# A four-layer graph network on eight cores: the opening's edge constant, bias rows and first features are done elsewhere

**Trace summary.** How to read it: one execution, slowest core, us unless ns; L and a number is a source line. 1 busy time by engine, 2 the same in 40 slices (tenths; PEclk the granted TensorE clock), 3 DMA queues, 4 the chain that set the end, 5 groups by cost and what they waited for, 6 DMA issues and landing times.

```text
span 295.9 us, 4747 instructions; the slowest of 8 cores (295.0 to 295.9 us)
## 1 busy us (share of the span) xinstructions
PE 284.8 (96%) x1678; PEld 251.3 (85%) x1678; DVE 193.4 (65%) x547; ACT 134.4 (45%) x289; POOL 91.0 (31%) x97
## 2 busy tenths in 40 slices
PE   8599999999999999999999999999999999999991
PEld 6389888888888888888888888898989898899991
DVE  5894777668677654766761343774658687777664
ACT  3651413333334636544432247456355645366573
POOL 5850021022121249744810036440104040311102
PEclk9999999999999999999999999999999999999997
DMA  7999998600400500413441000000000000001122
GB/s 157 324 329 162 208 160 197 209 2 27 116 0 2 142 3 0 142 39 106 143 101 43 0 0 2 0 3 0 0 2 0 3 0 2 0 0 38 72 74 106
DMA packets 14336, 21.57 MB, mean 73 GB/s; under 512 B 3557, under 2 KB 4325, under 8 KB 14312
## 3 DMA queue, kind: packets, MB, share of 16 engines
q1 hardware_dynamic: 14016, 21.14, 26.7%
q10 hardware_dynamic: 296, 0.11, 0.2%
HBM read 18.89 MB, written 2.10 MB: 71 GB/s over the span
## 4 chain that ended last, share of the span: by engine, by line
PE 93%; DVE 2%; DMA 2%; ACT 1%; issue 1%; SPq 0%
PE bank L462 61%; PE bank L677 8%; PE bank L576 7%; PE bank L477 5%; PE bank L652 4%; PE bank L456 2%; PE bank L699 2%; DMA xT_raw<-in_xT_dram 2%; DVE w_hop_k L1131 1%; PE bank L750 1%; PE bank L541 1%; DVE featT L1131 1%; DVE xs L1411 0%; PE bank L745 0%; ACT xs L857 0%
## 5 line engine op out<-in xcount | busy, mean ns | idle before, releaser
L462 PE MATMUL bank<-w_hop_q_v_qk,featT 128*128 128x320 f32 (+1 forms) x288 | 57.3, 345 | 0.0
L462 PEld LDWEIGHTS bank<-w_hop_q_v_qk,featT 128*128 128x128 f32 x288 | 45.4, 188 | 3.7
L462 PE MATMUL bank<-w_hop_edge_gcn,featT 128*128 128x256 f32 (+2 forms) x288 | 48.0, 321 | 0.0
L394 POOL TENSOR_TENSOR cols<-cols 128x1 f32<-128x1 f32 x32 | 18.0, 563 | 95.9 <-DVE cols L1151 89.9
L462 PE MATMUL bank<-w_gcn_v,featT 128*128 128x512 f32 x192 | 47.4, 396 | 0.0
L462 PEld LDWEIGHTS bank<-w_hop_edge_gcn,featT 128*128 128x128 f32 x288 | 41.6, 190 | 3.8
L462 PEld LDWEIGHTS bank<-w_gcn_v,featT 128*128 128x128 f32 x192 | 35.1, 188 | 6.8
L1131 DVE TENSOR_TENSOR featT<-bank,featT 128x512 fp32r<-128x512 f32 x32 | 22.0, 687 | 28.5 <-ACT featT L840 28.3
L840 ACT ACTIVATE nodes<-bank 128x512 fp32r<-128x512 f32 (+1 forms) x25 | 14.5, 579 | 44.3 <-DVE cols L1181 17.0
L857 ACT ACTIVATE xs<-xs,cols 128x512 f32<-128x512 f32 (+1 forms) x32 | 25.1, 800 | 19.5 <-DVE cols L1156 19.5
L462 PE MATMUL bank<-w_hop_k,featT 128*128 128x512 f32 x96 | 24.2, 397 | 3.1 <-DVE featT L1131 2.3
(11 more groups left out here) (138 smaller groups left out, 438.2 us busy)
## 6 DMA issues: line engine op xcount, KB each, us to landing
raw<-in_L_gnn_Wk_dram SPq DMA_DIRECT2D x12, 256.0 KB, 7.5
raw<-in_L_gnn_W_dram SPq DMA_DIRECT2D x12, 256.0 KB, 5.4
xT_raw<-in_xT_dram SPq DMA_DIRECT2D x8, 256.0 KB, 8.8
xs<-in_x_dram SPq DMA_DIRECT2D x8, 256.0 KB, 8.8
out_dram<-xs SPq DMA_DIRECT2D x7, 256.0 KB, 2.0
raw<-in_L_gnn_Wv_dram SPq DMA_DIRECT2D x4, 256.0 KB, 7.0
raw<-in_L_gnn_Wq_w_dram SPq DMA_DIRECT2D x4, 256.0 KB, 4.5
raw<-in_L_gnn_Wk_w_dram SPq DMA_DIRECT2D x4, 256.0 KB, 4.2
```

The lines of the kernel that those rows point to most:

```text
L394: nc.gpsimd.tensor_tensor(rstd[layer][p], var_eps[layer][p], minus_half, ALU.pow) \
L462: last = mm(dst, featT[:, f % IN_FLIGHT, a, c, :], w[:, b, c, cols], start=c == 0 and i == 0, stop=stop and c == C - 1 and i == 2)
```

**Timings so far.**

| | us |
|---|---|
| median of 3 runs | 298.91 (298.81 to 319.63) |
| the profiled execution | 297.7 |
| its span, first to last instruction, slowest core | 295.9 |
| spans of the eight cores | 295.0 to 295.9 |
| busy: PE / DVE / ACT / POOL | 284.8 / 193.4 / 134.4 / 91.0 |

**Reference program.**

```python
def _L0_gnn_ref(X, A, Wv, bv, aw, ab, Wk, bk):
    d = Wv.shape[1]                                   # 512
    Xw = X @ Wv + bv
    sj = Xw @ aw[:d, 0]
    si = Xw @ aw[d:, 0]
    e = leaky_relu(sj[:, None, :] + si[:, :, None] + ab[0], 0.2)
    alpha = A * exp(e)
    transition = alpha / (sum(alpha, -1) + 1e-12)
    H, Xk = 0, X
    for k in range(3):
        H = H + Xk @ Wk[k] + bk[k]
        Xk = transition @ Xk
    return relu(H)
# layer 1: three graph convolutions; layer 2: attention masked by adj;
# layer 3: w = softmax(sum(q k^T * adj)), output w * v
x = layernorm(x + layer(x, adj, ...))                 # four times
```

**Change tried.** GpSimd's four row steps ahead of its low halves go. The edge constant: aw and bv are loaded by SyncE over eight partitions of 128 values, VectorE multiplies and sums them per partition, ab stands in a ninth row, and a product with ones over nine rows on TensorE, behind chunk 2 of hop 1, puts the sum on all partitions; ScalarE copies it out ahead of its copies of hop 2. The hop biases are loaded over four partitions and added by GpSimd behind its first chunk of hop 2; four broadcasts replace one, and stand behind the adjacency loads. Pair 1's features are split in a first chunk and the rest. In the last layer one weight broadcast moves from before `first3(0)` to its middle.

```diff
@@ SyncE
             for c in range(1, C):
                 load_chunk(HOP0, c)
+            sp.dma_start(edge_vectors[:, 0, :], aw0.rearrange("(q n) b -> q (n b)", n=P)).then_inc(s["rows_loaded"], 16)
+            for a in range(2):
+                sp.dma_start(edge_vectors[a * C:(a + 1) * C, 1, :], bv0.rearrange("(q n) -> q n", n=P)) \
+                    .then_inc(s["rows_loaded"], 16)
+            sp.dma_start(sums[2 * C:2 * C + 1, 1:2], ab0.rearrange("(a n) -> a n", a=1)).then_inc(s["rows_loaded"], 16)
             for c in range(C):
                 load_chunk(HOP1, c)
                 load_chunk(EDGE, c)
             load(HOP2)
+            sp.dma_start(hop_row[:], bk0.rearrange("k (q n) -> q k n", n=P)).then_inc(s["hop_row_loaded"], 16)
...
             load(GCN1)
-            sp.wait_ge(s["pool_rows"], HOP_BIAS_ROW)
-            sp.dma_start(bias_hop[:], hop_row[0:1, 0:1, :].broadcast_to([1, P, D])).then_inc(s["hop_bias_loaded"], 16)
             load_xT(4)
             load_x(1)
             sp.wait_ge(s["pool_const"], 3)
             for g in HALVES:
                 sp.dma_start(adjT[g, :, g], adj_turned[g]).then_inc(s["adjT_loaded"], 16)
+            sp.wait_ge(s["pool_rows"], HOP_BIAS_ROW)
+            for q in range(C):
+                sp.dma_start(bias_hop[:, q * P:(q + 1) * P], hop_row[q:q + 1, 0:1, :].broadcast_to([1, P, P])) \
+                    .then_inc(s["hop_bias_loaded"], 16)
@@ GpSimd
-            product = rw_partial[0:1, :]
-            pool.wait_ge(s["aw_loaded"], 16)
-            link(nc.gpsimd.tensor_tensor(product, edge_rows[0:1, 0:D], edge_rows[0:1, D:], ALU.add))
-            pool.wait_ge(s["rows_loaded"], 16 * 3)
-            link(nc.gpsimd.tensor_tensor(product, product, edge_bias_row[0:1, 0:D], ALU.mult))
-            link(nc.gpsimd.tensor_tensor(hop_row[0:1, 0, :], hop_row[0:1, 0, :], hop_row[0:1, 1, :], ALU.add))
-            link(nc.gpsimd.tensor_tensor(hop_row[0:1, 0, :], hop_row[0:1, 0, :], hop_row[0:1, 2, :], ALU.add))
             for c in range(C):
                 low_chunk(HOP1, c)
             low_chunk(HOP2, 0)
+            pool.wait_ge(s["hop_row_loaded"], 16)
+            link(nc.gpsimd.tensor_tensor(hop_row[:, 0, :], hop_row[:, 0, :], hop_row[:, 1, :], ALU.add))
+            link(nc.gpsimd.tensor_tensor(hop_row[:, 0, :], hop_row[:, 0, :], hop_row[:, 2, :], ALU.add))
@@ TensorE
+            def broadcast_edge_const():
+                pe.wait_ge(s["edge_sums"], 1)
+                pe.wait_ge(s["rows_loaded"], 16 * 4)
+                rows = slice(0, 2 * C + 1)
+                mm(edge_const_ps, ones[rows, :], sums[rows, 1:2], start=True, stop=True).then_inc(s["rows_mm"], 1)
...
                     for p in range(2):
-                        if c == 0:
+                        if p == 1 and c == 0:
+                            pe.wait_ge(s["x0T_lead"], 2)
+                        elif c == p:
                             wait_x0T(p)
                         rows_chunk(hop0_ps[p], p, w_hop0, c, stop=False)
...
                         rows_chunk(hop1_ps[p], p, w_hop1, c, stop=False)
+                    if c == HALF:
+                        broadcast_edge_const()
...
-            broadcast_w3(0)
             for p in range(PAIRS - 4):
-                first3(p)
+                first3(p, before_chunk=lambda c: broadcast_w3(0) if p == 0 and c == HALF else None)
@@ ScalarE
-            x0T_high(1)
+            high(feat(1, H)[:, 0:1], xT_raw[:, 1, 0:1], s_xT_loaded[1], 16, s["x0T_lead"])
+            high(feat(1, H)[:, 1:], xT_raw[:, 1, 1:], s_xT_loaded[1], 16, s["x0T_hi"])
             for c in range(1, C):
                 high_chunk(HOP0, c)
             for c in range(C):
                 high_chunk(HOP1, c)
-                if c == HALF - 1:
-                    act.wait_ge(s["pool_rows"], EDGE_PRODUCT_ROW)
...
-                    act.dma_start(edge_const, sums[0:1, 3:4].unsqueeze(1).broadcast_to([1, P, 1])).then_inc(s["edge_const_loaded"], 16)
+            high(edge_const, edge_const_ps, s["rows_mm"], 3, s["const_out"])
             for c in range(C):
                 high_chunk(HOP2, c)
@@ VectorE
-            x0T_low(1)
+            low(feat(1, L)[:, 0:1], xT_raw[:, 1, 0:1], feat(1, H)[:, 0:1], s["x0T_lead"], 1, s["x0T_lead"])
+            low(feat(1, L)[:, 1:], xT_raw[:, 1, 1:], feat(1, H)[:, 1:], s["x0T_hi"], 2, s["x0T_lo"])
             for c in range(1, C):
                 low_chunk(HOP0, c)
+            dve.wait_ge(s["rows_loaded"], 16 * 4)
+            ve.tensor_tensor_reduce(out=edge_products[:], in0=edge_vectors[:, 0, :], in1=edge_vectors[:, 1, :], scale=1.0,
+                                    scalar=0.0, op0=ALU.mult, op1=ALU.add, accum_out=sums[0:2 * C, 1:2]) \
+                .then_inc(s["edge_sums"], 1)
```

More of the change, by code:

```diff
@@ L47, in build @@
     WARM_UP = 7
-    EDGE_PRODUCT_ROW, HOP_BIAS_ROW = 2, 4
+    HOP_BIAS_ROW = 2
     GROUP_SLOTS = GCN_STEPS * IN_FLIGHT
@@ L85, in build @@
         rw_partial = sb("rw_partial", [P, D])
-        hop_row = sb("hop_row", [1, 3, D])
-        edge_bias_row = sb("edge_bias_row", [1, D + LINE])
+        hop_row = sb("hop_row", [C, 3, P])
+        edge_vectors = sb("edge_vectors", [2 * C, 2, P])
+        edge_products = sb("edge_products", [2 * C, P])
         edge_raw = sb("edge_raw", [P, C, LINE // C])[:, :, 0:EDGE_COLS]
@@ L151, in build @@
         hop1_ps, hop0_ps = [bank[2], bank[3], bank[6]], bank[4:6]
-        aw_ps = bank[0:2]
+        aw_ps, edge_const_ps = bank[0:2], bank[7][:, 0:1]
         edge_bc_ps, trans0T_ps = bank[7][:, 0:N], bank[7][:, BANK - P:BANK]
@@ L193, in build @@
             aw_loaded rows_loaded bias_loaded consts_loaded adj_loaded out_stored
-            tables pool_const w_hi w_lo_dve w_lo_pool dve_setup ones_ready small_ready edge_weights
-            first_row_ready pool_rows edge_sums edge_const_loaded hop_bias_loaded rows_mm
+            tables pool_const w_hi w_lo_dve w_lo_pool dve_setup ones_ready edge_weights
+            first_row_ready pool_rows edge_sums x0T_lead hop_row_loaded hop_bias_loaded rows_mm const_out
             set_mm set_hi set_out row_weights qk3_hi qk3_lo key_bias
-            x0T_hi x0T_lo hop2_mm y2_hi y2_lo s_mm diag0 edge_i edge_bc_mm edge_sum edge_lrelu edge_exp
+            x0T_hi x0T_lo hop2_mm y2_hi y2_lo diag0 edge_i edge_bc_mm edge_sum edge_lrelu edge_exp
             alpha0 den0 inv0 trans0 trans0T_mm trans0T_hi trans0T_lo hop1_mm y1_hi y1_lo hop_mm hop_bias
@@ L888, in agg_high @@
                 high(feat(k, H), chunks(agg_ps[k % 2]), s["agg_mm"], k + 1, s["feat_hi"])
-            def load_row(dst, b, loaded):
-                act.dma_start(dst, b.rearrange("(a n) -> a n", a=1)).then_inc(loaded, 16)
-            load_row(edge_bias_row[0:1, 0:D], bv0, s["rows_loaded"])
             act.wait_ge(s["tables"], 2)
             act.dma_start(edge_rows[0:1, :], aw0.rearrange("n b -> b n")).then_inc(s["aw_loaded"], 16)
-            load_row(edge_bias_row[0:1, D:D + 1], ab0, s["rows_loaded"])
-            act.dma_start(hop_row[:], bk0.rearrange("(o k) n -> o k n", o=1)).then_inc(s["rows_loaded"], 16)
             x0T_high(0)
             high_chunk(HOP0, 0)
-            x0T_high(1)
+            high(feat(1, H)[:, 0:1], xT_raw[:, 1, 0:1], s_xT_loaded[1], 16, s["x0T_lead"])
+            high(feat(1, H)[:, 1:], xT_raw[:, 1, 1:], s_xT_loaded[1], 16, s["x0T_hi"])
             for c in range(1, C):
@@ L1179, in edge_columns @@
                 ve.tensor_scalar(diag[:, p, :], node_ident[:], s_ps[:, 0:1], None, ALU.mult).then_inc(s["diag0"], 1)
-                dve.wait_ge(s["edge_const_loaded"], 16)
+                dve.wait_ge(s["const_out"], 1)
                 ve.tensor_tensor(edge_i[p], s_ps[:, 1:2], edge_const, ALU.add).then_inc(s["edge_i"], 1)
@@ L1212, in hop_bias @@
                 dve.wait_ge(s["hop_mm"], p + 1)
-                dve.wait_ge(s["hop_bias_loaded"], 16)
+                dve.wait_ge(s["hop_bias_loaded"], 16 * C)
                 ve.tensor_tensor(hop0_ps[p % 2], hop0_ps[p % 2], bias_hop[:], ALU.add).then_inc(s["hop_bias"], 1)
@@ L1258, in _ @@
             dve.wait_ge(s["pool_const"], 2)
-            ve.tensor_tensor(node_ident[:], ident[:, 0:N], ident[:, N:P], ALU.add).then_inc(s["small_ready"], 1)
+            ve.tensor_tensor(node_ident[:], ident[:, 0:N], ident[:, N:P], ALU.add)
             def low_chunk(m, c):
```

**After the run.** Change in run time: +1.1%.

| | before | after |
|---|---|---|
| time, us | 298.8 (297.33 to 300.74) | 300.75 to 303.21 |
| after / before, 95% interval | | 1.0107 [1.0057, 1.0158] |
| the profiled execution, us | 297.7 | 303.21 |
| its span on the slowest core, us | 295.9 | 301.3 |
| median of the spans of the eight cores, us | 295.4 | 297.3 |

Executions in which one die ran at a lower clock throughout are left out of the comparison, on both sides. 1.0107 x 298.8 gives 302.0 us: 3.2 us slower. In the profiled executions the median core lost 1.9 us; the slowest lost more, and its mean granted clock was 0.983, where the others had 0.987 to 0.998.

The account below looks back on a forecast made before the run. The prediction took TensorE to bound the kernel, hardly stopping once it starts chunk 1 of the first hop. From 298.9 us it took 0.2 for the opening and 0.4 for the last layer: 298.3 us, range 297.0 to 299.6.

Parts of the forecast that it names:

- The bias rows' four later broadcasts should still arrive in time.: First hop's sum: the bias rows, broadcast behind the adjacency loads, land before they are wanted; no time was charged.
- The strongest way to the other side: First hop's sum: late bias broadcasts hold VectorE 2 us and with it TensorE, giving 300.6 us; slower overall had 0.03.
- the opening: Kernel's first part, into hop 2: between 0.6 us saved and 0.4 lost, 0.2 saved likeliest.
- TensorE starts chunk 1 of the first hop 1.6 us sooner: First hop: with GpSimd idle and pair 1's features split, TensorE starts chunk 1 about 1.6 us before the old 11.77.
- the 0.63 to 0.7 each that were taken: First hop: each low chunk on VectorE takes 0.63 to 0.7 us with GpSimd idle, against 1.35 before.
- ScalarE's eviction of the edge constant costs most of it again: Before hop 2: evicting the constant ahead of hop 2's weight copies loses most of the 1.6 us; hop 2 near 21.4.
- The terms from the product with ones to the start of hop 2: After 19.0 us: 0.3 for product and eviction, 0.6 for chunk 0's copy, 1.29 for GpSimd's low half.
- The last layer's 0.4 us: Last layer: the moved weight broadcast can take away a wait of 0.4 us.

**Why the prediction was wrong.**

The prediction was 298.3 us, in a range of 297.0 to 299.6, with 0.95 for a change within 2%. The kernel took 302.0 us, 1.07% more than before: within the 2%, and above the range.

**The step that failed: "The bias rows' four later broadcasts should still arrive in time."** The sum of three rows of bk goes by DMA from SBUF to all 128 partitions, 256 KB in all. The change moved the issue of that from 16.2 us to 28 us and later, and I gave it no duration. It lands at 40.3 us on the slowest core, and VectorE wants it at 37.3. This is the main cause of the loss: VectorE waits up to 3.1 us for it, TensorE stops for 1.1 to 2.2 us on seven of eight cores (median 1.5), and issuing the four broadcasts early again, with GpSimd's two short additions, brought the ratio from 1.0107 to 0.9979 [0.9954, 1.0004]. In that kernel TensorE came no earlier to the first edge broadcast (the first product behind hop 2's 36; 26.4 us at the median of the cores, 26.3 in the changed kernel), so that what came back is the stop. Broadcasts and additions were not moved apart, and with the additions where the change put them the broadcasts could not have been issued at the old place: on the slowest core the additions ended at 24.2 us. The price stood in the trace. Before, the one broadcast took 14.9 us from issue to landing, and in a part of that time all DMA queues together moved 40 GB/s. The stretches of 2 us (busy TensorE, granted clock, busy share of the DMA engines, GB/s), before:

```profile
24.00:26.00 2.00, 2.00 (x19) 1.00 1.20 212
26.00:28.00 2.00, 2.00 (x18) 1.00 0.80 40
28.00:30.00 2.00, 2.00 (x10) 1.00 0.78 94
```

and after:

```profile
30.00:32.00 2.00, 2.00 (x10) 1.00 0.76 48
32.00:34.00 2.00, 1.91 (x10) 1.00 0.71 25
34.00:36.00 2.00, 2.00 (x19) 1.00 0.71 27
36.00:38.00 2.00, 2.00 (x14) 1.00 0.70 23
```

From 32 to 38 us the DMA engines look 70% busy and move 23 to 27 GB/s: 256 KB at 25 GB/s are 10.5 us. Issued early, part of this runs beside the weight loads; issued late, it stands alone, and in front of it stand the adjacency loads. The size of its rows made no difference: with one broadcast of 2 KB rows in place of the four of 512 B the rows were there at the same 40.3 us.

**The strongest way to the other side was named, and it came.** It was described as those broadcasts landing behind their first use, holding VectorE for 2 us, with 300.6 us as its time. The mechanism is the one measured. It was set aside without a row: the range ended at 299.6 us, below the time that this very case would give, while the landing time that decides between the two had not been worked out. Its price was near as well: 2 us for VectorE, where the trace has 0.8 to 3.1. The 302.0 us are above its 300.6 because the opening lost time too and the clock fell on the slowest core.

**TensorE starts chunk 1 of the first hop 1.6 us sooner: held on the profiled core.** It started at 9.99 us instead of 11.77 there, and 1.1 us sooner at the median of the seven cores in each trace that stop in front of it. The product time shrank as well (18 products in 4.3 us on most cores, 4.7 to 5.0 before), and hop 1 starts at 13.9 us instead of 15.6 (medians). VectorE's three low chunks took 2.02 us instead of 4.05, at the 0.63 to 0.7 each that were taken. How much of the gain is owed to GpSimd's silence is shown for two of its four steps: with its two long additions put back ahead of its low halves hop 1 started at 14.2 us, so those are worth 0.3 us. The other 1.4 us come from what stayed changed (the split of pair 1's features, the loads moved off ScalarE's queue, the two steps for the edge constant), and were not taken apart.

**ScalarE's eviction of the edge constant costs most of it again: right, and undersized.** The opening was taken between 0.6 us saved and 0.4 lost; the first edge broadcast came 1.0 us later than before (26.3 against 25.3). The terms from the product with ones to the start of hop 2 (0.3, 0.6 and 1.29) make 2.2 us, and 21.2 instead of the 21.4 that was written; this took 2.6 us. Even so hop 2 began level (core 4: 20.83 us, 20.91 before). The loss lies in its products up to the first edge broadcast, 5.5 us on that core instead of 4.3: VectorE's low halves, done at 21.8 us before, were done at 23.0, and the products need them.

Two edits say what of this belongs to what. From the start of hop 1 to the first edge broadcast (medians) the kernel before took 9.8 us and the changed one 12.3. With the bias work done early, so that no addition of GpSimd stands beside these low halves, it was 11.8; with the constant copied out behind hop 2's weights as well, 11.0. So the additions, which the sum did not have, cost 0.5 us, and the early copy 0.9; 1.2 us are left and were not taken apart. The second edit took the median span from 295.7 to 294.3 us, and the ratio from 0.9979 to 0.9924.

**The last layer's 0.4 us: held, and there was more.** The wait for ScalarE's diagonal is no longer among TensorE's waits. From the first edge broadcast to the end a kernel with the moved weight broadcast, and with no stop for the bias rows, took 269.3 us, where the kernel before took 270.0.

**Not in the sum at all: the clock after a stop.** In the profiled execution core 2 stopped for 2.2 us in front of hop 0's chunk 1, and its 18 products took 5.96 us, where most others took 4.3, at a granted clock of 0.75 over 12 to 17 us. The late broadcasts did not cause that: with them issued early one core of eight took 5.95 us for the same products. Behind the stop of 2.2 us for the bias rows the clock of core 2 was 0.50, 1.2 GHz, from 42 to 44 us; the six cores that stopped for 1.1 to 2.0 us kept 1.00. Core 2 ended at 301.3 us, the median at 297.3. In the kernel with only the constant copied out late the stops were 1.6 to 3.0 us, the clock fell behind them on six of eight cores of the profiled execution (0.72 to 0.86 over 36 to 42 us), and the time was 301.93 us, no better than the changed kernel's.

**What to carry to other kernels.**

Before a DMA is moved later, read two things from the trace: when its data are first used, and how long it took when the queues were otherwise idle (GB/s, not the busy share); here 12 us of delay met a slack of 4.5 us, as the data had landed at 31.1 and were used at 35.6. The broadcast out of one or four neighbouring partitions was a slow transfer with rows of 512 B and of 2 KB alike (23 to 30 GB/s); issue such a one early, where other loads can run beside it. And when a gain upstream doesn't reach the end, look for the arrival that it runs into: the late copy of the edge constant was worth nothing while the bias rows were late, and 0.5% once they were early.

**What the runs showed of the hardware.**

A broadcast from SBUF ran at 23 to 30 GB/s both from one partition with rows of 2 KB (in stretches of 2 us between 32 and 38 us: 30, 28, 25) and from partitions 0 to 3 with rows of 512 B (25, 27, 23). The Trainium skill, in "SBUF — State Buffer", section "Door 1: The DMA port swizzle", says that partitions 0 to 3 lie on one of 16 DMA ports, and gives 27.6 GB/s for them; both measurements agree with it. By that page the rate grows with the number of ports that the partitions reach; no run here has sources on more than one, so that the port as the cause is not shown.

GpSimd additions on one partition of 512 or four of 128 elements held up VectorE's work on all 128 partitions. VectorE's three subtractions of 128x512 took 1.89 us with nothing of GpSimd beside them, 2.56 when they began while GpSimd made one of its own, 3.09 with two additions of 4x128 besides, and 4.72 with two of 1x512 instead. So the additions cost VectorE 0.53 and 2.16 us. They grew themselves: those of 4x128 from 0.45 us alone to 0.90, those of 1x512 from 1.26 to 1.72. The Trainium skill, same page, section "Who interferes with whom", says that a VectorE instruction with two SBUF inputs and a GpSimd instruction that reads SBUF exclude each other for a whole instruction. The trace agrees in kind: both sides wait, and VectorE lost no more than the two additions take alone, 0.9 and 2.5 us. So GpSimd's time counts in such a place, and not the number of partitions it works on.
